# The first batch's way to its row scores in halves of 512 tokens

### Which function is being tuned?

```python
def _L0_attn_ref(x, Wq, bq, Wk, bk, Wv, bv, ln_g, ln_b, Wo, bo):
    q = x @ Wq + bq
    k = x @ Wk + bk
    v = x @ Wv + bv
    ...
    attn_logits = jnp.einsum('bghnd,bmhd->bghnm', q, k)
    attn_logits = jnp.where(causal[None, None, None, :, :], attn_logits, NEG_INF)
    attn = jax.nn.softmax(attn_logits, axis=-1)
    out = jnp.einsum('bghnm,bmhd->bghnd', attn, v)
    ...
...
x = L0_attn_x
x = x + _layernorm(_L0_attn_ref(_layernorm(x, axis=-1), ...), axis=-1)
x = x + _layernorm(_L0_ffn_ref(_layernorm(x, axis=-1), ...), axis=-1)
```

### What does the change do?

For the first batch alone, VectorE takes the norm's statistics and applies it in two halves, with one power on GpSimd; the other roots are made from one power on VectorE. The transposes, their copy, the projections (q and k of the first half, then of the second), the parts, the stores and the loads go by halves. VectorE makes the parts that GpSimd made. The first rows wait for the first half's loads, and for the second's where they need them. The clearing of five of the six K buffers moves behind the parts, the statistics of batches 1 and 2 ahead of the first row. ScalarE runs a small exponential early. The value weights of the second layer go to the queue of the other weights, behind the first batch's loads.

```diff
@@ -147,12 +147,12 @@
         gap = lambda k: k if apart else 1
-        self.put(("prep", j, "ln"), t, False)
+        self.put(("prep", j, "ln"), -LEAD - 3 + j if j in (1, 2) else t, False)
         t = self.put(("prep", j, "xt"), t + gap(4))
-        t = self.put(("prep", j, "q", 0), t + gap(2))
-        t = self.put(("prep", j, "q", 1), t + 1)
-        t = self.put(("prep", j, "k", 0), t + 1)
-        t = self.put(("prep", j, "k", 1), t + 1)
+        order = [(i, c) for i in "qk" for c in range(NC)] if apart else [(i, c) for c in range(NC) for i in "qk"]
+        t += gap(2) - 1
+        for i, c in order:
+            t = self.put(("prep", j, i, c), t + 1)
         self.put(("prep", j, "store"), t + gap(3), False)
@@ -350,7 +351,7 @@
             banks.product(piece_, "vector", 1, MAKING[stage_], READING[stage_])
-        elif stage_.startswith("ln") and piece_ not in late_no:
+        elif stage_.startswith("ln") and piece_ not in late_no and piece_ != OPENER:
             ln_no[piece_] = len(ln_no)
@@ -587,6 +593,33 @@
+        def store_first(eng, i, c):
+            st, which = ((q_st[0], QPARTS), (k_st[0], KPARTS))[i]
+            view = st.rearrange("(b u) j c d n -> b c (u j) d n", u=UPB)[0]
+            eng.wait_ge(first_made, 2 * c + i + 1)
+            for n in range(NB):
+                eng.dma_start(view[n][:, :, c * CH:(c + 1) * CH], parts[i][which[n]][:, c * CH:(c + 1) * CH]
+                              ).then_inc(first_stored[i][c], 16)
+        def load_first(eng, i, c):
+            st, dst = ((q_st[0], QB[0]), (k_st[0], KB[0]))[i]
+            eng.wait_ge(first_stored[i][c], 16 * NB)
+            for h in range(HG):
+                eng.dma_start(dst[32 * h:32 * h + ROWS, c * CH:(c + 1) * CH],
+                              st[0][h][:, :, c * CH:(c + 1) * CH].rearrange("c d n -> (c d) n")
+                              ).then_inc(first_loaded[c], 16)
+        def parts_kept(eng, j):
+            if j == 1:
+                for i in range(2):
+                    for c in range(NC):
+                        wait(eng, first_stored[i][c], 16 * NB)
+            else:
+                wait(eng, parts_stored, 16 * 2 * NB * (j - 1))
         def load_stack(eng, u, st, dst):
@@ -624,8 +657,12 @@
                 qt, half, width, g, _ = ROWSOF[u][r]
-                if r == 0:
-                    pe.wait_ge(qk_loaded[u % QRING], 16 * 2 * HG * (u // QRING + 1))
+                if u == 0:
+                    wait(pe, first_loaded[0], 16 * 2 * HG)
+                    if qt // 4 or half:
+                        wait(pe, first_loaded[1], 16 * 2 * HG)
+                elif r == 0:
+                    pe.wait_ge(qk_loaded[u % QRING], 16 * 2 * HG * (u // QRING + (u % QRING > 0)))
                 q, k = QB[u % QRING], KB[u % QRING]
@@ -690,19 +727,30 @@
                 if stage == "xt":
+                    of = new_banks(piece)
                     if j == 0:
                         pe.wait_ge(const_ready, 3)
-                    wait(pe, norm_done, ln_no[("prep", j, "ln")] + 1)
-                    transposes(new_banks(piece), XH[:, b, :]).then_inc(scalar_ready, 1)
+                        for c, signal in enumerate((first_half, scalar_ready)):
+                            pe.wait_ge(first_normed, c + 1)
+                            for t in range(4 * c, 4 * c + 4):
+                                ins = nc.tensor.transpose(PS[:, of[c], (t % 4) * P:(t % 4 + 1) * P],
+                                                          XH[:, b, t * P:(t + 1) * P], ident[:, :])
+                            ins.then_inc(signal, 1)
+                    else:
+                        wait(pe, norm_done, ln_no[("prep", j, "ln")] + 1)
+                        transposes(of, XH[:, b, :]).then_inc(scalar_ready, 1)
                 elif stage in ("q", "k"):
                     c = piece[3]
-                    wait(pe, scalar_taken, scalar_no[("prep", j, "xt")] + 1)
+                    if j == 0 and c == 0:
+                        wait(pe, first_taken, 1)
+                    else:
+                        wait(pe, scalar_taken, scalar_no[("prep", j, "xt")] + 1)
                     w = (wq_s if stage == "q" else wk_s)[a]
                     nc.tensor.matmul(new_narrow(piece), w[:, :], xT[:, c * CH:(c + 1) * CH],
                                      start=True, stop=True).then_inc(scalar_ready, 1)
                 elif stage == "v":
                     c = piece[3]
-                    wait(pe, weights_loaded[a], 16 * 2 * D // (wv1, wv2)[a].shape[1])
+                    wait(pe, weights_loaded[a], LOADED[a])
                     bank = new_narrow(piece)
@@ -1027,38 +1075,61 @@
-            def norms():
+            def opening():
                 b2 = lambda x: x[:, :, :].rearrange("p a i -> p (a i)")
+                dve.wait_ge(x_loaded[0], 16)
+                for t in range(NT):
+                    ins = V.bn_stats(late_st[:, t, :], X[:, 0, t * D:(t + 1) * D])
+                ch.link(ins)
+                for t in range(NT):
+                    ins = V.bn_aggr(late_mv[:, t, :], late_st[:, t, :])
+                ch.link(ins)
+                V.tensor_scalar(late_var[:, :], late_mv[:, :, 1], EPS, 1.0, ALU.add, ALU.mult).then_inc(first_spread, 1)
                 dve.wait_ge(qk_weights, 16 * len(qk_loads))
                 for i, w in enumerate((wq_s[0], wk_s[0], wq_s[1], wk_s[1])):
                     ins = V.tensor_tensor(squares[:, i, :], w[:, :], w[:, :], ALU.mult)
                 ins.then_inc(squares_ready, 1)
-                V.tensor_tensor(b2(bscaled), b2(bqk_s), b2(bqk_s), ALU.mult)
-                for buf in KB:
-                    ins = V.memset(buf[:, :], UNIT)
-                ins.then_inc(cleared, 1)
-                dve.wait_ge(cleared, 1)
-                dve.wait_ge(norms_ready, 1)
-                ch.link(V.scalar_tensor_tensor(b2(bound), PS[:, AC, 0:4], float(D), b2(bscaled), ALU.mult, ALU.add))
-                V.tensor_scalar(b2(bound), b2(bound), 2.0, 1e-30, ALU.mult, ALU.add).then_inc(bounds_ready, 1)
+                ch.link(V.tensor_tensor(b2(bscaled), b2(bqk_s), b2(bqk_s), ALU.mult))
+                dve.wait_ge(first_root, 1)
+                for c in range(NC):
+                    for t in range(4 * c, 4 * c + 4):
+                        ins = V.tensor_scalar(XH[:, 0, t * D:(t + 1) * D], X[:, 0, t * D:(t + 1) * D],
+                                              late_mv[:, t, 0:1], late_rstd[:, t:t + 1], ALU.subtract, ALU.mult)
+                    ins.then_inc(first_normed, 1)
+                    if c == 0:
+                        dve.wait_ge(norms_ready, 1)
+                        ch.link(V.scalar_tensor_tensor(b2(bound), PS[:, AC, 0:4], float(D), b2(bscaled), ALU.mult,
+                                                       ALU.add))
+                        V.tensor_scalar(b2(bound), b2(bound), 2.0, 1e-30, ALU.mult, ALU.add).then_inc(bounds_ready, 1)
+                root, inverse, square = (roots[:, k, :, :] for k in range(3))
                 dve.wait_ge(roots_ready, 1)
+                V.tensor_tensor(square, root, root, ALU.mult)
+                ch.link(V.reciprocal(inverse, root))
                 for i in range(2):
-                    ins = V.scalar_tensor_tensor(scales[:, :, i], roots[:, 0, :, 1 - i], SCALE ** 0.5,
-                                                 roots[:, 1, :, i], ALU.mult, ALU.mult)
+                    ins = V.scalar_tensor_tensor(scales[:, :, i], inverse[:, :, 1 - i], SCALE ** 0.5, root[:, :, i],
+                                                 ALU.mult, ALU.mult)
                 ch.link(ins)
-                ch.link(V.scalar_tensor_tensor(b2(scales), roots[:, 2, :, :].rearrange("p a i -> p (a i)"), TOP,
-                                               b2(scales), ALU.mult, ALU.min))
+                ch.link(V.scalar_tensor_tensor(scales[:, :, :], square, TOP, scales[:, :, :], ALU.mult, ALU.min))
                 V.tensor_tensor(b2(bscaled), b2(bqk_s), b2(scales), ALU.mult).then_inc(scales_ready, 1)
+            def first_parts(piece):
+                i, c = "qk".index(piece[2]), piece[3]
+                half = slice(c * CH, (c + 1) * CH)
+                wait(dve, scalar_taken, scalar_no[piece] + 1)
+                ch.link(V.tensor_copy(parts[i][0][:, half], qk[i][:, half]))
+                V.tensor_tensor(parts[i][1][:, half], qk[i][:, half], parts[i][0][:, half], ALU.subtract
+                                ).then_inc(first_made, 1)
             dve.wait_ge(const_ready, 2)
             for k in range(2):
                 for a in range(2):
                     V.memset(mx[a][k][:, :, :, :], 3e38)
+            V.memset(KB[0][:, :], UNIT).then_inc(cleared, 1)
             for t in range(FIRST, END):
-                if t == FIRST + 1:
-                    norms()
                 for u in range(len(ORDER)):
@@ -1069,6 +1140,14 @@
                         late(piece)
+                    elif piece == OPENER:
```

(97 more changed lines are left out.)

### What did one profiled run look like?

One profiled execution on the slowest core, in us unless ns is written; L12 is line 12 of the kernel. 1 busy time (PEld: TensorE's weight loads), 2 busy tenths in 40 slices (PEclk: granted clock), 3 DMA queues, 4 the chain that ended last, 5 costly groups with the idle time before them and its releaser, 6 DMA issues.

```text
span 1490.0 us, 29187 instructions
## 1 busy us (share of the span) xinstructions
PE 1377.3 (92%) x10419; PEld 508.6 (34%) x10496; DVE 1185.5 (80%) x2857; ACT 1085.7 (73%) x1791; POOL 402.0 (27%) x836
## 2 busy tenths in 40 slices
PE   3799999999999999998999988999999998999996
PEld 2232223323222222322333333333333332244564
DVE  3978888789999999998987767899999998852243
ACT  2156776766678888687799755788998986888754
POOL 5510004302410000240451250143515125112234
PEclk8669999999999999999999988999999998899998
DMA  4420010111020010011011100010010110100000
GB/s 133 124 60 21 20 39 25 43 36 35 17 60 6 16 28 17 22 58 31 15 50 26 33 18 10 17 23 22 16 57 23 29 42 14 32 4 5 18 8 15
DMA packets 50674, 47.18 MB, mean 32 GB/s; under 512 B 19744, under 2 KB 34016, under 8 KB 50528
## 3 DMA queue, kind: packets, MB, share of 16 engines
q1 hardware_dynamic: 47696, 43.91, 11.2%
q10 hardware_dynamic: 2832, 1.40, 0.4%
HBM read 24.96 MB, written 20.19 MB: 30 GB/s over the span
## 4 chain that ended last, share of the span: by engine, by line
PE 72%; DVE 13%; issue 5%; POOL 4%; ACT 3%; DMA 1%; SPq 0%; ACTq 0%; POOLq 0%; DVEq 0%
PE PS L677 22%; PE PS L633 13%; PE PS L777 8%; PE PS L788 8%; DVE mx L852 8%; PE PS L650 7%; PE PS L686 4%; PE PS L659 4%; PE PS L701 2%; PE PS L610 1%; DVE bnst L865 1%; ACT PR L1100 1%; ACT PR L1104 1%; PE PS L708 1%; DVE masked L849 1%
## 5 line engine op out<-in xcount | busy, mean ns | idle before, releaser
L852 DVE TENSOR_REDUCE mx<-PS 128x1 f32<-128x512 f32 x1280 | 804.8, 684 | 89.6 <-PE PS L633 79.1
L1100 ACT ACTIVATE PR<-PS 128x1024 f32<-128x1024 f32 (+3 forms) x541 | 494.4, 919 | 178.3 <-PE PS L659 95.0
L677 PE MATMUL PS<-PR,vsb 128*32 128x512 f32 (+3 forms) x3584 | 446.7, 571 | 0.0
L1104 ACT ACTIVATE PR<-PS 128x512 f32<-128x512 f32 (+3 forms) x710 | 359.8, 570 | 86.7 <-PE PS L650 55.3
L650 PE MATMUL PS<-Q,K 27*128 27x512 f16 (+3 forms) x1792 | 391.5, 369 | 32.0 <-DVE mx L852 14.9
L633 PE MATMUL PS<-K,Q 24*128 24x512 f16 (+3 forms) x1792 | 343.8, 375 | 18.8 <-DMA K<-k_st 11.1
L849 DVE CUSTOM_DVE_ANT_0 masked<-PS,causal 128x384 bf16<-128x384 f32 (+3 forms) x512 | 226.8, 487 | 59.4 <-PE PS L633 57.1
L633 PEld LDWEIGHTS PS<-K,Q 24*128 24x128 f16 x1792 | 87.2, 91 | 518.2 <-issue 164.8
L1295 POOL TENSOR_TENSOR acc<-acc,ys 128x256 f32<-128x256 f32 x128 | 94.2, 741 | 264.8 <-ACT ys L1182 246.5
L650 PEld LDWEIGHTS PS<-Q,K 27*128 27x128 f16 x1792 | 104.0, 91 | 126.0 <-DVE mx L852 49.5
L788 PE MATMUL PS<-w,hT 128*128 128x128 f32 x1024 | 145.4, 286 | 0.8 <-DVE mx L852 0.4
(11 more groups left out here) (136 smaller groups left out, 940.8 us busy)
## 6 DMA issues: line engine op xcount, KB each, us to landing
Q<-q_st SPq DMA_DIRECT2D x144, 48.0 KB
K<-k_st SPq DMA_DIRECT2D x140, 48.0 KB
q_st<-part SPq DMA_DIRECT2D x24, 256.0 KB, 3.0
k_st<-part SPq DMA_DIRECT2D x21, 256.0 KB, 3.5
o_st<-OS SPq DMA_DIRECT2D x256, 18.0 KB
oT<-o_st SPq DMA_DIRECT2D x7, 512.0 KB, 4.4
X<-in_L_attn_x_dram SPq DMA_DIRECT2D x4, 512.0 KB, 8.8
out_dram<-acc SPq DMA_DIRECT2D x8, 256.0 KB, 2.3
```

The costliest lines, as they stand in the source:

```text
L677: ins = nc.tensor.matmul(PS[32 * h:32 * h + 32, AC, o:CH], vsb[j % VRING][:, kt, 9 * head:9 * head + 32], PR[t % PRING][:, h, o:CH], start ...
L852: V.tensor_reduce(top, bank[:, 0:width], AX.X, ALU.max, negate=True).then_inc(vector_taken, 1)
L1100: A.activation(to[:, 2 * g:2 * g + 2, o:CH], PS[:, lo:hi + 1, o:CH], ACT.Exp).then_inc(scalar_taken, 2)
L1104: A.activation(to[:, 2 * g + hp, o:CH], PS[:, k, o:CH], ACT.Exp).then_inc(scalar_taken, 1)
```

### What were the times without the change?

| | |
|---|---|
| three runs | 1487.22, 1487.38, 1475.33 us |
| profiled execution's own time | 1491.78 us |
| its span | 1490.0 us |
| TensorE busy | 92% |
| VectorE busy | 80% |
| ScalarE busy | 73% |
| GpSimd busy | 27% |
| TensorE's waits just before the transposed scores (L650) and the rows (L633) | 32.0 and 18.8 us |
| first store of q's parts issued | 25.02 us |
| first row score starts | 36.25 us |

### What was predicted before the run?

A chain of single pieces was taken to bound the opening up to the first row scores, then VectorE's row maxima; 2.6 + 3.3 + 3.8 = 9.7 us off 1487.2 gave 1477.5 us, range 1464 to 1485.

### Did it help?

Change in run time: -0.75%.

The changed kernel takes 1470.46 us in the median of 20 runs (1466.1 to 1481.5), the kernel before 1481.67 us in the median of 20 (1475.33 to 1487.38; the 1487.22 known earlier was the median of the first three of these). The ratio is 0.9925 with a 95% interval of 0.9909 to 0.9942: about 11 us faster, between 8.6 and 13.5. The profiled execution took 1476.43 us, that of the kernel before 1491.78; each is longer than the median of its kernel.

What follows compares the result with a forecast made beforehand.

Steps and rivals of the forecast that it cites:

- The gain of 9.7 us: Whole kernel: 2.6 from the start, 3.3 of statistics and 3.8 of transpose waits, 9.7 us off 1487.2.
- a first row 2.6 us earlier: Opening: VectorE reaches its first row at about 34 instead of 36.55, so the start gains 2.6 us.
- 3.3 us of statistics that leave the row stage: Row stage: two statistics of 1.64 us each move ahead of VectorE's first row, 3.3 us less.
- 3.8 us of waits for transposes: Row stage: norms made early, so VectorE's waits of 1.62 and 2.20 us for transposes go, 3.8 in the sum.
- The last parts: Opening: VectorE takes over the parts, about 1.2 us a piece, and the last come at about 23.7.
- two value pieces: VectorE's queue before its first row: two value pieces after five memsets, 1.5 us.
- The absolute time: Whole kernel: 1477.5 us, from 1487.2 less 9.7, range 1464 to 1485.
- within 1%: Whole kernel: time within 1% of the kernel before, chance 0.68, against 0.28 for faster and 0.04 for slower.
- VectorE's queue, not the transfers, sets the first row: Opening: first half loaded at about 27, but memsets, value pieces and statistics hold VectorE's first row to about 34.
- The first scaling of q: Opening: a shorter chain to the first loads brings this scaling from 19.22 to about 14.7.
- The way to slower: Score lines: a different PSUM bank plan grows TensorE's waits of 32.0 and 18.8 by half; slower by over 1%, chance 0.04.
- The 1493 us: Whole kernel: time given if TensorE's score-line waits grew by half, 25 us, after the gain.

### Why was the prediction right?

The main cause: VectorE takes its first row 4.05 us earlier, because the way to the first loads got shorter, and the stage of row maxima behind it is 6.66 us shorter, because the statistics of two batches and the waits that hung on them left it. So ScalarE's first exponential comes 10.71 us earlier, and from there the two kernels run nearly alike to the end. The timed gain is 11.2 us of 1481.7 (8.6 to 13.5).

- **The gain of 9.7 us.** It was put together from a first row 2.6 us earlier, 3.3 us of statistics that leave the row stage and 3.8 us of waits for transposes that go with them. The profiles show 4.05 (36.55 to 32.50), 3.11 less work of VectorE in the stage and 3.55 less idle time. TensorE's two transposes there had waited 2.51 and 3.12 us for GpSimd's norm and now wait 0.97 and 1.14 for VectorE. Only the first term was off by more than half a microsecond: VectorE came to its first row at 32.50, not 34. The last parts were done at 22.97 where 23.7 was forecast, and two value pieces took 1.22 us where 1.5 was.
- **The absolute time.** 1477.5 was forecast and 1470.5 measured. Of the 7.0 us between, 5.5 come from subtracting from 1487.2, the median of three runs; over 20 runs the kernel before takes 1481.67. The other 1.5 match what the first row gained beyond the forecast. That "within 1%" was the likeliest outcome also held, but against 1487.2 the same time would have been 1.1% less; the forecast had named this chance.
- **VectorE's queue, not the transfers, sets the first row.** The forecast had the first half loaded at about 27 and VectorE at its first row only at 34, behind five buffer clears, two value pieces and the statistics. This was the step that kept the start's gain small, and it held. After the change the first half's operands are at TensorE at 25.78 and VectorE reads at 32.50 without a wait. With the statistics put back among the rows, the first row came at 29.80; with five of the buffer clears moved to GpSimd, at 27.82. Both are what was taken out of VectorE's queue, within 0.7 us.
- **The statistics are about half of the gain.** Moved alone, in the kernel before, with one line of the schedule and the wait that its order needs, they gave a ratio of 0.9963 (0.9940 to 0.9985), some 5 us with an interval from 2 to 9: VectorE had waited 10.69 us for the first loads there, 3.18 us of statistics fit in, and the stage of row maxima went from 50.28 to 42.16 us. The change without them gave 0.9967 (0.9940 to 0.9993), though its median, 1481.29, is no better than that of the kernel before, so its share is not shown by time alone. In the profiles the two reach the first exponential 7.40 and 6.64 us earlier, together 3.3 more than the 10.71 of the whole change: once the loads come early, VectorE has no wait left to hide the statistics in, and pays their 3.18 us ahead of the first row.
- **Half-size transfers gave nothing that shows.** With whole stores and loads and all else as changed, the ratio was 0.9933 (0.9908 to 0.9958) against 0.9925, and the first row came 1.36 us earlier. In the change ScalarE issues the store of k's first half between the scalings; it waits for the parts and then issues for 1.94 us, so q's second half is scaled at 19.95, and without that at 17.45. The run took away both at once, the halves and this hold-up; halves without it were not run. Nor does half the size take half the time: from the first issue of k's store to the issue of its load went 3.82 us for 512 tokens (17.96 to 21.78 in the changed kernel), and for 1,024 4.92 in the kernel before (27.25 to 32.17) and 6.01 in the run with whole transfers (20.57 to 26.58). The Trainium skill, "DMA: Bandwidth & Descriptors", section "Anatomy of one DMA — SWDGE (gpsimd) path", gives a transfer on GpSimd's path a fixed part beside one that grows with its size; these transfers go by other queues, and the three durations agree in kind.
- **What made the way shorter.** The first scaling of q was forecast at 14.7 and came at 14.79, 19.22 before. Between the weights' squares and the bounds before lay six buffer clears, and GpSimd's parts stood behind 3.48 us of clearing and ended at about 27.2. Now the bounds are done at 10.79 instead of 15.30, the scales at 12.85 instead of 19.02, and VectorE's parts run from 15.60 to 22.97. The scales are even early: ScalarE waits for TensorE's projection until 14.79, so the norm and the projection set the start now. This is read from the two traces; which of the norm, the clears and the powers is worth how much was not run apart.
- **The way to slower** that the forecast feared, a worse plan of PSUM banks, did not come: TensorE's waits at the two score lines were 31.8 and 17.9 us, 32.0 and 18.8 before. The 1493 us given for that case is a slip: 1477.5 and 25 add up to 1502.5. The forecast of 1477.5 does not use it.

### What carries over to other kernels?

Where an engine waits for a first load, move work of the next stages into that wait; here one line of the schedule, moved alone, was worth some 5 of the 11 us that a rewritten opening gave. Once the load is early, count the engine's own queue in front of the first use: a transfer that lands 6.7 us before its reader gets there needs no halves. When something on that queue is taken away, look at what the next consumer waits for: with the clears gone, the first row gained 4.68 us and 2.02 of them went at once to a longer stage, in which TensorE waited 3.66 us for a load that stood behind others.

### What did the runs show that was not expected?

The time of one kernel follows the granted clock of the run closely: the 33 runs of the kernel before in the experiments go from 1475.17 us at a mean granted clock of 0.965 over 1481.73 at 0.958 to 1496.1 at 0.946. A spread of 21 us is larger than every effect studied here, so differences of a few microseconds were read from places in the timeline, not from single times.

The runs of the six kernels were not granted the same clock: on average 0.956 for the change without the moved statistics, 0.957 for the clears on GpSimd, 0.958 for the kernel before, 0.959 for the whole transfers, 0.960 for the statistics alone and 0.961 for the change. An estimate, from straight lines of one slope through the times of these 95 runs (33 of them of the kernel before) over their clocks (1.1 us for each 0.001): at the same clock the change takes 8.6 us less than the kernel before, the change without the statistics 5.9, the whole transfers 8.5, the clears on GpSimd 10.3 and the statistics alone 3.1, each within about 1 us. So at one clock the clears on GpSimd would gain 1.8 us on the change, and the statistics put back would cost 2.7. The estimate has a flaw: a kernel that spends less time in an opening at a low clock has a higher mean clock for that alone, so part of a gain is taken out with the clock.

A busy TensorE does not show full clock by that alone. In the kernel before (start:end, length, then busy time and instructions of TensorE, its weight loads, VectorE, ScalarE and GpSimd, then the granted TensorE clock, DMA share and GB/s):

```profile
80.00:100.00 20.00, 19.78 (x89) 7.15 (x88) 14.01 (x38) 10.74 (x19) 4.85 (x6) 0.50 0.27 80
100.00:120.00 20.00, 19.10 (x186) 5.70 (x185) 15.23 (x58) 14.32 (x25) 0.98 (x4) 0.98 0.11 27
```

From 80 to 100 us it was busy for 19.78 of 20 us and was granted 0.50 of its clock, the lower of its two levels, 1.2 GHz; from 100 to 120 it was granted 0.98. With the statistics moved alone, the grant was 0.89 already from 75 to 80 us and 1.00 behind it, with the whole transfers 0.87 from 70 to 75, while the changed kernel ran at 0.50 from 60 to 90. In these two profiles ScalarE's first copied output came 14.9 and 15.0 us after its first exponential, in the others 20.0 to 20.2. With one profile of each kernel it stays open whether that belongs to the kernel or to the run.
